# Graph convolution with layer norm: output rows that carry the root of their degree, and a last stage run a chunk at a time

### Which function is being tuned?

```python
deg = jnp.sum(adj, axis=0) + 1.0
dinv = deg ** (-0.5)
adj_ = dinv[:, None] * adj * dinv[None, :]
support = input @ weight
out = adj_ @ support + input @ self_weight + bias
out = jax.nn.relu(out) + input
mu = jnp.mean(out, axis=-1, keepdims=True)
var = jnp.mean((out - mu) ** 2, axis=-1, keepdims=True)
return (out - mu) * jax.lax.rsqrt(var + LN_EPS) * ln_gamma + ln_beta
```

### What was edited?

Before, `agg` times the weight was multiplied by `dinv` of its row, in PSUM, by four instructions a step, and then added to the self product, which ScalarE had copied out. Now each output row carries the factor sqrt(deg): `x` for the self product, the bias and the residual row are multiplied by it, and the layer norm's epsilon by deg. So both products and the bias accumulate in one PSUM bank, with four such banks instead of two and two. On VectorE this adds two multiplies of 128 x 2048 a chunk (`turn_x`, `scale_rows`); GpSimd makes the roots, once a block; ScalarE sets the bias in four instructions of 128 x 128 instead of one of 128 x 512. The order changes too: TensorE now finishes all the products of piece 93 before steps 0 to 3, all of piece 94 before steps 4 to 7, the first half of 95 before steps 8 to 13, the second half before 14 and 15. VectorE takes a chunk's four steps in one run behind the next chunk's collect. Step 12 gets its gamma and beta on VectorE, as 13 and 14 did; some adds of the main loop are placed elsewhere.

```diff
-SOONER = {0: (6, 2), 8: (6, 1), 9: (6, 0), 12: (5, 3), 13: (5, 3), 17: (6, 1)}
-COPIED = {1: 5, 2: 7, 4: 9}
+SOONER = {0: (6, 2), 8: (6, 1), 9: (6, 0), 12: (5, 3), 13: (5, 3), 17: (6, 0)}
+COPIED = {1: 6, 2: 7, 4: 9}
...
-FAST = 3
+FAST = 4
...
+                nc.gpsimd.tensor_tensor(root[:, g0:g0 + n], degree[:, 0:n], dinv[:, k % 2, 0:n],
+                                        ALU.mult).then_inc(root_ready, 1)
...
             n, every = SEQ - CHUNKS + 1, GROUPS[LAST]
             pe.wait_ge(added, ADDS_BEFORE[SEQ])
-            products(n, range(0, 7))
-            for f in range(0, 3):
-                self_and_agg(f)
-            products(n, range(7, every))
-            for f in range(3, 5):
+            products(n, range(0, every))
+            for f in range(0, 4):
                 self_and_agg(f)
             n = SEQ - CHUNKS + 2
             pe.wait_ge(collected, 2 * PIECES)
-            products(n, range(0, 4))
-            for f in range(5, 7):
+            products(n, range(0, every))
+            for f in range(4, 8):
                 self_and_agg(f)
-            products(n, range(4, 7))
-            self_and_agg(7)
-            products(n, range(7, every))
-            for f in range(8, 11):
-                self_and_agg(f)
             pe.wait_ge(collected, 3 * PIECES)
             half_products(0, range(0, every))
...
+            for f in range(8, 14):
+                self_and_agg(f)
             pe.wait_ge(collected, 3 * PIECES + PIECES // 2)
             half_products(1, range(0, every))
...
+            for f in range(14, OUTS):
+                self_and_agg(f)
...
+                for b in range(OUT_TILES):
+                    tile = out_tile(f) + b
+                    last = nc.scalar.activation(out_ps[f % 4][:, b * D:b * D + D], bias_sb, ACT.Copy,
+                                                scale=root_out[:, tile:tile + 1])
+                last.then_inc(bias_set, 1)
...
             def turn_x(j):
                 dve.wait_ge(squares_loaded[j], 16 * QUARTERS)
...
+                nc.vector.tensor_tensor(squares, squares, by_row, ALU.mult).then_inc(squares_scaled, 1)
+                dve.wait_ge(squares_scaled, j + 1)
                 nc.vector.transpose(x_t[j], x_t[j]).then_inc(xt_ready, 1)
...
+            def scale_rows(j):
...
+                nc.vector.tensor_tensor(x_row[j], x_row[j], by_row, ALU.mult).then_inc(rows_scaled, 1)
...
-                for b in range(OUT_TILES):
-                    tile = out_tile(f) + b
-                    at = aggw_ps[f % 2][:, b * D:b * D + D]
-                    last = nc.vector.scalar_tensor_tensor(at, at, dinv_out[:, tile:tile + 1], pre[u][:, b, :],
-                                                          ALU.mult, ALU.add)
-                last.then_inc(pre_done, 1)
...
             collect(0)
             turn_x(3)
-            for f in range(0, 3):
+            scale_rows(0)
+            collect(1)
+            for f in range(0, 4):
                 output(f)
-            collect(1)
-            for f in range(3, 8):
-                output(f)
+            scale_rows(1)
             collect(2)
-            for f in range(8, 11):
+            for f in range(4, 8):
                 output(f)
             collect(3, range(0, 2))
-            for f in range(11, 13):
+            scale_rows(2)
+            scale_rows(3)
+            for f in range(8, 14):
                 output(f)
             collect(3, range(2, 4))
-            for f in range(13, OUTS):
+            for f in range(14, OUTS):
                 output(f)
...
-            gamma_and_beta(OUTS - 3, 2)
+            gamma_and_beta(OUTS - 4, 2)
+            gamma_and_beta(OUTS - 3, 3)
```

More of the change, by code:

```diff
@@ L124, in gcn_kernel @@
         minus_half = sb("minus_half", [P, MOST])
-        dinv = sb("dinv", [P, N // SQ])
-        dinv_out = sb("dinv_out", [P, N // P])
+        dinv = sb("dinv", [P, 2, MOST])
+        root = sb("root", [P, N // SQ])
+        root_out = sb("root_out", [P, N // P])
+        eps_degree = sb("eps_degree", [P, N // P])
         junk = sb("junk", [P, 2, BANK], BF16)
@@ L166, in agg_rows @@
             return agg[:, s, :].rearrange("p (t q r) -> p t q r", q=QUARTERS, r=SQ)
[L169 to L175, removed]
+        last_v = tiles4(bank[1][:, (OUTS - 1) % 4, :])
+        late_normed = {OUTS - 4: tiles4(bank[0][:, 3, :]), OUTS - 3: tiles4(bank[0][:, 2, :]), OUTS - 2: tiles4(bank[0][:, 0, :])}
+        FREE = OUTS - 3
+        last_mean_var = bank[0][:, 1, 0:(OUTS - FREE) * OUT_TILES * 2].rearrange("p (f b v) -> p f b v", f=OUTS - FREE, v=2)
+        out_ps = [bank[1][:, u, :] for u in range(4)]
         landed = [[sem(f"landed{i}_{p}") for p in range(PIECES)] for i in range(LANDINGS)]
@@ L189, in gcn_kernel @@
         const_loaded = sem("const_loaded")
-        dinv_out_ready = sem("dinv_out_ready")
+        root_ready = sem("root_ready")
+        root_out_ready = sem("root_out_ready")
+        eps_ready = sem("eps_ready")
+        squares_scaled = sem("squares_scaled")
+        rows_scaled = sem("rows_scaled")
         rows_loaded = [sem(f"rows_loaded{j}") for j in range(CHUNKS)]
@@ L195, in gcn_kernel @@
         collected = sem("collected")
-        self_done = sem("self_done")
-        self_read = sem("self_read")
         bias_set = sem("bias_set")
         aggw_done = sem("aggw_done")
-        pre_done = sem("pre_done")
         relu_done = sem("relu_done")
@@ L266, in _ @@
                 sp.dma_start(out_view[:, out_tile(f):out_tile(f) + OUT_TILES, :], res[u]).then_inc(stored[u], 16)
-            for i, f in enumerate((OUTS - 3, OUTS - 1, OUTS - 2)):
+            for i, f in enumerate((OUTS - 4, OUTS - 3, OUTS - 1, OUTS - 2)):
                 u = f % 4
@@ L315, in power @@
             def power(k, a, b):
-                g0 = FIRST[k] // SQ
-                nc.gpsimd.tensor_tensor(dinv[:, g0 + a:g0 + b], degree[:, a:b], minus_half[:, a:b],
+                nc.gpsimd.tensor_tensor(dinv[:, k % 2, a:b], degree[:, a:b], minus_half[:, a:b],
                                         ALU.pow).then_inc(dinv_ready, 1)
             def scale(k, a, b):
-                par, g0 = k % 2, FIRST[k] // SQ
-                d = dinv[:, g0 + a:g0 + b].unsqueeze(2).to_broadcast([P, b - a, D])
+                par = k % 2
+                d = dinv[:, par, a:b].unsqueeze(2).to_broadcast([P, b - a, D])
                 nc.gpsimd.tensor_tensor(xs[:, par, a:b, :], xs[:, par, a:b, :], d, ALU.mult).then_inc(scaled, 1)
@@ L330, in copies @@
                     pool.wait_ge(scaled, len(CUTS) * k)
+                    pool.wait_ge(root_ready, k)
                 nc.gpsimd.tensor_copy(xs[SQ:2 * SQ, par, 0:n, :], xs[0:SQ, par, 0:n, :]).then_inc(copied, 1)
@@ L345, in degrees_and_scale @@
                     scale(k, a, b)
+                g0 = FIRST[k] // SQ
+                nc.gpsimd.tensor_tensor(root[:, g0:g0 + n], degree[:, 0:n], dinv[:, k % 2, 0:n],
+                                        ALU.mult).then_inc(root_ready, 1)
             nc.gpsimd.memset(minus_half[:, :], -0.5).then_inc(half_set, 1)
@@ L356, in _ @@
                         pool.dma_start(dst, src).then_inc(const_loaded, 16)
-            turned = dinv[:, :].rearrange("p (T q) -> p T q", q=QUARTERS)
-            pool.wait_ge(scaled, len(CUTS) * BLOCKS)
+            turned = root[:, :].rearrange("p (T q) -> p T q", q=QUARTERS)
+            pool.wait_ge(root_ready, BLOCKS)
             for q in range(QUARTERS):
@@ L362, in _ @@
                 if q:
-                    pool.wait_ge(dinv_out_ready, q)
-                nc.gpsimd.tensor_copy(dinv_out[at, :], turned[at, :, q]).then_inc(dinv_out_ready, 1)
-            pool.wait_ge(dinv_out_ready, QUARTERS)
+                    pool.wait_ge(root_out_ready, q)
+                nc.gpsimd.tensor_copy(root_out[at, :], turned[at, :, q]).then_inc(root_out_ready, 1)
+            pool.wait_ge(root_out_ready, QUARTERS)
+            nc.gpsimd.tensor_tensor(eps_degree[:, :], root_out[:, :], root_out[:, :], ALU.mult).then_inc(eps_ready, 1)
+            pool.wait_ge(eps_ready, 1)
+            nc.gpsimd.tensor_scalar(eps_degree[:, :], eps_degree[:, :], EPS, None, ALU.mult).then_inc(eps_ready, 1)
             pool.wait_ge(const_loaded, 5 * 16)
@@ L409, in _ @@
             power(f + 4)
-            gain(f + 1)
-            add_beta(f + 1)
         @block.tensor
@@ L444, in self_product @@
             def self_product(f):
-                u, j, m = f % 2, f // PIECES, f % PIECES
+                u, j, m = f % 4, f // PIECES, f % PIECES
                 if m == 0:
@@ L453, in self_product @@
                     rows = slice((m * OUT_TILES + b) * P, (m * OUT_TILES + b + 1) * P)
-                    mm = nc.tensor.matmul(self_ps[u][:, b * D:b * D + D], x_t[j][:, rows], ws_sb,
-                                          start=False, stop=True, skip_group_check=True)
-                mm.then_inc(self_done, 1)
+                    mm = nc.tensor.matmul(out_ps[u][:, b * D:b * D + D], x_t[j][:, rows], ws_sb,
```

(71 more changed lines are left out.)

### What does the profiler show before the change?

How to read it: one execution, slowest core, us unless ns; L and a number is a source line. 1 busy time by engine, 2 the same in 40 slices (tenths; PEclk the granted TensorE clock), 3 DMA queues, 4 the chain that set the end, 5 groups by cost and what they waited for, 6 DMA issues and landing times.

```text
span 964.5 us, 21773 instructions
## 1 busy us (share of the span) xinstructions
PE 918.5 (95%) x8576; PEld 455.2 (47%) x8576; DVE 826.9 (86%) x726; ACT 715.4 (74%) x2572; POOL 297.7 (31%) x503
## 2 busy tenths in 40 slices
PE   0989999999999999999999999999999999999993
PEld 0444444444444444444444444444444444444773
DVE  7898999898889879889888897798887888875897
ACT  6797776677868868877778778697778777790574
POOL 1332234133133123123232331341232213313496
PEclk9999999999999999999999999999999999999997
DMA  9998999998999989998899989899988999899423
GB/s 338 380 376 299 376 331 305 330 323 293 329 295 318 316 299 331 303 323 296 325 303 312 311 304 329 289 333 305 320 302 314 309 308 316 297 284 201 123 67 88
DMA packets 255174, 286.95 MB, mean 298 GB/s; under 512 B 39952, under 2 KB 252944, under 8 KB 255072
## 3 DMA queue, kind: packets, MB, share of 16 engines
q1 hardware_dynamic: 254912, 285.24, 87.9%
q0 software_dynamic: 160, 0.33, 0.2%
HBM read 281.35 MB, written 4.19 MB: 296 GB/s over the span
## 4 chain that ended last, share of the span: by engine, by line
PE 87%; SPq 4%; DVE 4%; DMA 2%; POOL 1%; issue 1%; ACT 0%; DVEq 0%; POOLq 0%
PE bank L424 84%; SPq L239 4%; DMA store<-in_adj_dram 2%; PE bank L437 1%; DVE bank L689 1%; PE bank L466 1%; PE bank L454 1%; DVE stats L705 1%; DVE store L615 0%; DVE store L698 0%; POOL rstd L372 0%; DVE agg L661 0%; DVE partial L632 0%; POOL store L387 0%; SPq L225 0%
## 5 line engine op out<-in xcount | busy, mean ns | idle before, releaser
L424 PE MATMUL bank<-store,xs 32*128 32x512 f32 x8104 | 871.4, 587 | 3.4 <-POOL xs L323 3.1
L536 ACT ACTIVATE junk<-store 128x512 bf16<-128x512 f32 (+1 forms) x1238 | 659.1, 534 | 192.0 <-DVE store L615 103.6
L615 DVE STREAM_TRANSPOSE store<-store 128x1408 f32<-128x1408 f32 (+2 forms) x384 | 602.0, 1588 | 112.9 <-DMA store<-in_adj_dram 103.7
L424 PEld LDWEIGHTS bank<-store,xs 32*128 32x128 f32 x8104 | 414.2, 185 | 457.7 <-issue 449.9
L536 ACT ACTIVATION_READ_ACCUMULATOR junk<-store 128x1 f32 x1238 | 231.7, 187 | 0.0
L626 DVE TENSOR_TENSOR agg<-agg,bank 128x2048 f32<-128x2048 f32 x65 | 146.3, 2251 | 4.9 <-PE bank L424 4.9
L331 POOL COPY xs<-xs 32x1408 f32<-32x1408 f32 (+2 forms) x24 | 31.6, 1315 | 326.2 <-DMA xs<-in_x_dram 326.2
L323 POOL TENSOR_TENSOR xs<-xs,dinv 128x384 f32<-128x384 f32 (+2 forms) x72 | 67.2, 948 | 3.8
L317 POOL TENSOR_TENSOR dinv<-degree,minus_half 128x3 f32<-128x3 f32 (+3 forms) x48 | 59.1, 1232 | 1.9
L297 POOL TENSOR_TENSOR row_sum<-partial 128x11 f32<-128x11 f32 (+2 forms) x24 | 5.0, 208 | 172.3 <-ACT junk L536 157.0
L287 POOL TENSOR_TENSOR first_sum<-partial 128x11 f32<-128x11 f32 (+2 forms) x24 | 5.1, 211 | 108.6 <-ACT junk L536 108.6
(11 more groups left out here) (47 smaller groups left out, 199.0 us busy)
## 6 DMA issues: line engine op xcount, KB each, us to landing
store<-in_adj_dram SPq DMA_DIRECT2D x336, 704.0 KB, 7.0
store<-in_adj_dram SPq DMA_DIRECT2D x32, 576.0 KB, 9.0
store<-in_adj_dram SPq DMA_DIRECT2D x16, 448.0 KB, 7.0
store<-in_x_dram SPq DMA_DIRECT2D x16, 256.0 KB, 4.4
out_dram<-store SPq DMA_DIRECT2D x16, 256.0 KB, 2.3
xs<-in_x_dram SPq DMA_DIRECT2D x21, 176.0 KB, 2.9
xs<-in_x_dram SPq DMA_DIRECT2D x2, 144.0 KB, 9.0
xs<-in_x_dram SPq DMA_DIRECT2D x1, 112.0 KB, 6.6
```

The source lines that it names most:

```text
L424: mm = nc.tensor.matmul(to[:, q, :], xs[strip, k % 2, g, :], tiles[strip, :, SQ * g:SQ * g + SQ], start=g == 0 and not continues(n), stop= ...
L536: nc.scalar.activation(junk[:, count[0] % 2, 0:size].rearrange("p (t r) -> p t r", r=SQ), chunk_store(n)[:, tiles, SQ * g:SQ * g + SQ], AC ...
L615: nc.vector.transpose(here, here).then_inc(transposed, 1)
```

### How long did it take before?

| what | before |
|---|---|
| time of the profiled execution | 967.09 us |
| span of the profile | 964.5 us |
| TensorE busy | 918.5 us (95%) |
| VectorE busy | 826.9 us (86%) |
| GpSimd busy | 297.7 us (31%) |
| granted TensorE clock, mean of the span | 0.994 |
| row factor, line 689, 64 instructions | 18.0 us, 348 ns each |
| GpSimd busy from 910 to 920 us | 9.33 us of 10 |
| VectorE busy from 910 to 920 us | 9.66 us of 10 |

### What was predicted before the run?

The prediction took GpSimd to bound the last 75 us, fed late at step 3: plus 5 us, minus 1.8 us at the end, about plus 3.2 us, 970.0 us, with a range of 966.2 to 972.8.

### Did it help?

Change in run time: +0.33%.

The kernel after takes 971.22 us (median of 5 runs, 970.78 to 971.95) against 966.79 us. The measured ratio is 1.0033, with a 95% interval from 1.0022 to 1.0044. It is not the quotient of these two medians, which is 1.0046; where both kernels were timed once more (further down) that quotient is 1.0028. The loss is small and clear of the noise. The profiled execution of the kernel after took 971.55 us, with a span of 969.8 us and a mean granted clock of 0.991.

What follows compares the result with a forecast made beforehand.

Steps and rivals of the forecast that it cites:

- GpSimd sets the pace of the last stage: Last 75 us: GpSimd's powers come every 3.95 us from step 3 to step 11, with almost no idle time.
- the row factor on VectorE is mostly not on the path: Last 75 us: 18.0 us leave VectorE, mostly off the path; part returns as eight multiplies of 128 x 2048.
- the variance of step 3 comes near 918: Step 4: TensorE done with piece 94 at 914.5, VectorE collects (2.5 us), gives out the variance about 1 us later.
- the 4 us that were forecast: At the power of step 3, 912.92 before: GpSimd starves some 4 us and is 5 us behind.
- GpSimd then goes at the same pace, only 5 us behind: After the power of step 3: GpSimd's work ahead of step 15's power is unchanged, so the 5 us lag stays.
- About 1.8 us come back at the end: End of the last stage: about 1 us no longer lost plus an end about 0.8 us shorter, minus 1.8 us.
- The 1 us that the kernel before lost near its end: Near the end of the kernel before: about 1 us more lost by GpSimd, counted as coming back.
- The shorter end, put at 0.8 us: Behind the last power: fewer gammas and betas make the new end about 0.8 us shorter.
- the call of slower: Whole kernel: slower than before, chance 0.65, against 0.20 for within 0.2% and 0.15 for faster.
- The strongest way to the other side: Last stage: step 4 feeds GpSimd early enough, VectorE's end is lighter, about 964.8 us; chance of faster 0.15.

### Why was the prediction right?

The main cause of the measured outcome is the new order of the last stage. With the arithmetic of the kernel before and only the order changed, the ratio was 1.0080 (medians of 974.67 us against 968.04); with everything of the change but the order, it was 0.9981 (966.32 against 968.11); the whole change has 1.0033. So the order costs 0.5 to 0.8%, and the rest of the change gives some of it back. The order does it in two ways: it gives GpSimd the variance of step 3 some 5 us later, and it puts two of the new multiplies of `x` back to back beside a busy GpSimd. The forecast had the first and missed the second.

- **GpSimd sets the pace of the last stage, and the row factor on VectorE is mostly not on the path: right for the middle of the stage.** In the kernel after, GpSimd's powers come every 3.89 us (937.52, then 953.07 four steps later) with no idle time between, and the chain that ended last runs over GpSimd. Before, GpSimd was nearly as full, but VectorE and TensorE were level with it: the chain that ended last ran over them from 920 us on, and the powers of steps 1, 2 and 12 waited 1.36, 1.26 and 0.61 us for a variance from VectorE. What the leaving row factor is worth, no run took alone; the multiplies that came in its place take VectorE 20.1 us against its 18.0.
- **TensorE finishes piece 94 before step 4, so the variance of step 3 comes near 918 and GpSimd starts step 3 some 5 us late: right.** The forecast had TensorE done with piece 94 at 914.5; the collect started at 914.25, the variance was given out at 917.73, and the power started at 917.97, 5.05 us behind the 912.92 of before. GpSimd did not stand idle for the 4 us that were forecast, only for 0.85: the power of step 2 started 2.1 us later than before and was held for another 2.0 beside a multiply. With the order changed alone, GpSimd waited 4.56 us in that place. With the variance of step 3 given out before the collect, its power came at 914.55 and the kernel took 968.0 us in place of 970.77.
- **GpSimd then goes at the same pace, only 5 us behind: wrong in one term.** The forecast counted the multiplies of `x` as VectorE time off the path. Two of them stand back to back behind the collect of the first half of piece 95, and hold GpSimd: a beta took 3.20 us and a power 3.07 where their like take 1.27 and 1.02, so the lag at step 7 was 8.80 us. With one operand of these two multiplies in PSUM, the beta and the power took 1.28 and 1.02 us, and the kernel 966.97 us in place of 970.77. This is the Trainium skill's rule in "SBUF — State Buffer", section "Who interferes with whom": a VectorE instruction with two SBUF inputs contends with a GpSimd instruction that reads SBUF, one with at most one such input outside the 2-port modes does not. The trace agrees, with 3.07 against 1.02 us.
- **About 1.8 us come back at the end: too small.** The 1 us that the kernel before lost near its end came back as 0.88 us between steps 7 and 15. The shorter end, put at 0.8 us, gave 2.62 (from the start of the last power to the end of the span 9.19 us before, 6.57 after), so 3.5 in all. Step 12's gamma and beta left GpSimd, and the last stores go out over 4.88 us, not crowded into some 2 us. With the order changed alone this end took 9.24 us, with the old order and all else of the change 6.5: it belongs to the rest of the change.
- **The sum.** The forecast was 5 - 1.8 = +3.2 us; the trace has 5.05 + 3.75 - 0.88 - 2.62 = +5.3 us of span. The medians stand 4.43 us apart, 2.7 when both kernels were timed again. Three missed terms partly cancel: a hold of nearly 4 us, 1.7 us more given back, and 0.8 us that the new arithmetic saves outside the span of the profile. That the forecast time came so close was in good part luck.
- **Late variance or hold: which of the two costs the time?** Either. With the variance alone given out early the kernel took 968.0 us, with the hold alone taken away 966.97, and the kernel before took 968.11. Each is worth about the whole loss, for without the other the time given back elsewhere covers it. So the kernel as the forecast saw it, with the late variance and without this hold, was measured, and it was no slower than before (ratio 0.9991): that the call of slower came true hangs on the hold that the forecast missed.
- **The strongest way to the other side, no starvation and a lighter end, at about 964.8 us: it did not happen, but it was well put.** With the old order and all else of the change, GpSimd reached step 3 at 913.09, and the kernel took 966.32 us against 968.11, although three multiplies still held a shift each (1.79, 1.24 and 2.00 us in place of 0.20).

What stays open: of the 1.8 us that the change without its order gained, some 0.8 lie outside the span of the profile; the shares of the rest between the lighter end, the row factor and the adds placed elsewhere in the main loop, no run took apart.

### What carries over to other kernels?

When a late stage runs at the pace of one engine, ask of a new order when that engine gets its input, not how busy the others are: here a run of four steps put a statistic of 0.15 us behind 9.7 us of matmuls and a collect. Work that is taken from an engine off the path and put back in another form is free only if it doesn't hold the engine on the path; a large VectorE operation with both inputs in SBUF belongs where GpSimd is idle. Change order and arithmetic separately: one half of this change was a small gain and the other a loss.

### What did the runs show of the hardware?

- A VectorE multiply of 128 x 2048 float32 with both inputs in SBUF (2.25 us alone) makes a GpSimd operation beside it wait: a power of 1.02 us took 3.06 us (911.12, beside the multiply of 910.61 to 913.31), a beta 3.20 us. The wait can go both ways: two such multiplies, 4.5 us alone, took 6.02 us in the kernel after. In the kernel with the early variance the same two took 4.49 us, and only GpSimd waited (1.69 and 3.31 us in place of 0.20 and 1.27). With one operand in PSUM two operations of the same size took 4.48 us and held nothing.
- Who starts first matters, by GpSimd's spans, which are rough: a power that started 0.2 us ahead of the multiply took 1.02 us, and the shift behind it 1.38 us in place of 0.20. The Trainium skill, in "SBUF — State Buffer", section "SBUF: two separate sides", says that the one that starts first gets the port pair for its whole instruction; the multiply in that run took 2.28 us, hardly longer than alone, so for this power of 128 x 4 the trace does not show a hold of VectorE over the whole of its span.
- Stretching one operation and starving the next do not simply add: with the second chunk's multiply cut down to one tile as well as the variance early, step 3 came 0.9 us earlier and step 4 waited 1.59 us in place of 0.51.
